# A transformer block on eight cores: the second feed-forward product on scaled f16 pairs

### Which function is being tuned?

```python
h1 = _ln(x, n1_g, n1_b)
x = _attn(h1, h1, q1, k1, v1, o1_w, o1_b, heads) + x
h2 = _ln(x, n2_g, n2_b)
x = _attn(h2, context, q2, k2, v2, o2_w, o2_b, heads) + x
h3 = _ln(x, n3_g, n3_b)
proj = h3 @ ff_w1 + ff_b1
a, g = jnp.split(proj, 2, axis=-1)
ff = a * jax.nn.gelu(g, approximate=False) @ ff_w2 + ff_b2
return ff + x
```

### Which lines change?

`w2_h`, `w2_l`, `ff_h` and `ff_l` become f16. For that `w2` and the tile's activations are scaled by powers of two that are worked out on the chip, from the maxima of `w2`, of the first weight and of its bias; the factor of the output is divided by both. ScalarE's copies take the scale along. GpSimd scales the raw value in an operation of its own, into `ff_s` for each tile, before it subtracts. Raw `w2` gets its own buffer and is loaded right behind the first weight. Its maxima are taken by VectorE in the preparation, its high part is made in step 2 and its low part in step 3.

```diff
-        w2_h, w2_l = sb("w2_h", [P, NM, D], f32r), sb("w2_l", [P, NM, D], f32r)
+        w2_h, w2_l = sb("w2_h", [P, NM, D], f16), sb("w2_l", [P, NM, D], f16)
+        raw_w2 = sb("raw_w2", [P, NM, D], f32)
...
-        ff_h, ff_l = sb("ff_h", [P, 2, N], f32r), sb("ff_l", [P, 2, N], f32r)
+        ff_h, ff_l = sb("ff_h", [P, 2, N], f16), sb("ff_l", [P, 2, N], f16)
+        ff_s = sb("ff_s", [P, 2, N], f32)
...
                 for n, (a, b) in enumerate(W2_PARTS):
                     pool.wait_ge(w2_hi.sem, w2_hi.at(0, n + 1))
-                    nc.gpsimd.tensor_tensor(w2_l[:, a:b, :], raw_w2[:, a:b, :], w2_h[:, a:b, :].bitcast(f32),
+                    nc.gpsimd.tensor_scalar(raw_w2[:, a:b, :], raw_w2[:, a:b, :], sc[:, S_W2:S_W2 + 1], None,
+                                            ALU.mult).then_inc(w2_scaled.sem, 1)
+                    pool.wait_ge(w2_scaled.sem, w2_scaled.at(0, n + 1))
+                    nc.gpsimd.tensor_tensor(w2_l[:, a:b, :], raw_w2[:, a:b, :], w2_h[:, a:b, :],
                                             ALU.subtract).then_inc(w2_lo.sem, 1)
...
             def ff_lo(m, e):
+                pool.wait_ge(ffp_done.sem, ffp_done.at(e, m + 1))
...
+                nc.gpsimd.tensor_scalar(ff_s[:, m % 2], ff_g[:, m % 2], sc[:, FS:FS + 1], None, ALU.mult).then_inc(ffs_done.sem, 1)
+                pool.wait_ge(ffs_done.sem, ffs_done.at(e, m + 1))
                 pool.wait_ge(ffh_done.sem, ffh_done.at(e, m + 1))
...
-                nc.gpsimd.tensor_tensor(ff_l[:, m % 2], ff_g[:, m % 2], ff_h[:, m % 2].bitcast(f32),
-                                        ALU.subtract).then_inc(ffl_done.sem, 1)
+                nc.gpsimd.tensor_tensor(ff_l[:, m % 2], ff_s[:, m % 2], ff_h[:, m % 2], ALU.subtract).then_inc(ffl_done.sem, 1)
...
@@ GpSimd: w2_lo_part() leaves step_first and becomes the first work of step_third
@@ ScalarE: the load of w2 goes behind the loads of w1; cut_w2() leaves step_first for step_second, after cut_w1(4)
-                    nc.scalar.activation(w2_h[:, a:b, :], raw_w2[:, a:b, :], ACT.Copy).then_inc(w2_hi.sem, 1)
+                    nc.scalar.activation(w2_h[:, a:b, :], raw_w2[:, a:b, :], ACT.Copy,
+                                         scale=sc[:, S_W2:S_W2 + 1]).then_inc(w2_hi.sem, 1)
...
-                nc.scalar.activation(ff_h[:, m % 2], ff_g[:, m % 2], ACT.Copy).then_inc(ffh_done.sem, 1)
+                nc.scalar.activation(ff_h[:, m % 2], ff_g[:, m % 2], ACT.Copy,
+                                     scale=sc[:, FS:FS + 1]).then_inc(ffh_done.sem, 1)
...
@@ TensorE, ff2
                 pe.wait_ge(ffl_done.sem, ffl_done.at(e, m + 1))
+                if e == 0 and m == 0:
+                    pe.wait_ge(w2_lo.sem, w2_lo.at(0))
...
@@ VectorE, scales_maxima, phase_c, w1_constants and step_first
+                if phase == 2:
+                    link(last)
+                    abs_max(mxm[:, S_W2:S_W2 + 1], mx_w2)
+                    last = V.scalar_tensor_tensor(mxm[:, S_FF:S_FF + 1], mxm[:, S_W1:S_W1 + 1], float(D), mx_b1,
+                                                  ALU.mult, ALU.max)
...
+                    link(abs_max(mx_b1, cvec[:, C_W1:C_W1 + 2 * NM]))
...
-                put(D3, inverse(S_W1), 1.0, 1.0)
+                put(FS, sc[:, S_FF:S_FF + 1], 128.0, sc[:, S_FF:S_FF + 1])
+                put(FS, sc[:, FS:FS + 1], 1.0, inverse(S_W1))
+                put(T0, inverse(S_FF), 1.0 / 128.0, inverse(S_FF))
+                put(D3, inverse(S_W2), 1.0, sc[:, T0:T0 + 1])
...
                 for n in range(NT):
                     reduce1(n, 0, tab["max", n][0])
+                    dve.wait_ge(w_loaded[L_W2].sem, w_loaded[L_W2].at(0))
+                    abs_max(mx_w2[:, n:n + 1], raw_w2[:, n, :])
```

More of the change, by code:

```diff
@@ L38 @@
 NC1 = 2 * FF // CW
+NS = 9
 def xattn_block(nc, t, out):
@@ L78, in xattn_block @@
         sel = sb("sel", [NC * H, NC, 3 * P], f16)
-        ones = sb("ones", [8, P], f32)
+        ones = sb("ones", [NS, P], f32)
         gs = sb("gs", [P, 3, 3], f32)
@@ L84, in xattn_block @@
         bias1, bias2, bias3 = (biases[:, k, :] for k in range(3))
-        mx = sb("mx", [P, 28 + 3 * NC1], f32)
+        mx = sb("mx", [P, 28 + 3 * NC1 + NM + 1], f32)
+        mx_w2, mx_b1 = mx[:, 28 + 3 * NC1:28 + 3 * NC1 + NM], mx[:, 28 + 3 * NC1 + NM:]
         mx_raw = sb("mx_raw", [P, 4 * 3], f32)
-        mxm = sb("mxm", [P, 8], f32)
-        mxr, mxd = sb("mxr", [8, 4], f32), sb("mxd", [8, 8], f32)
-        rp = sb("rp", [P, 8], f32)
+        mxm = sb("mxm", [P, NS], f32)
+        mxr, mxd = sb("mxr", [NS, 4], f32), sb("mxd", [NS, NS], f32)
+        rp = sb("rp", [P, NS], f32)
         sc = sb("sc", [P, 16], f32)
@@ L157, in xattn_block @@
         ps_pv, ps_t0 = ps_ff1, ps[:, 4:6, :].rearrange("p a b -> p (a b)")
-        (S_QKV, S_Q2, S_KV2, S_CTX, S_O1, S_O2, S_W1, E1, E2, D1, D2, D3, T0) = range(13)
+        (S_QKV, S_Q2, S_KV2, S_CTX, S_O1, S_O2, S_W1, S_W2, S_FF, E1, E2, D1, D2, D3, T0, FS) = range(16)
         x_loaded, xb_loaded, c_loaded = (Event(n, 16) for n in ("x_loaded", "xb_loaded", "c_loaded"))
@@ L197, in xattn_block @@
         ff1_done, gelu_done, ffp_done = Event("ff1_done", NM), Event("gelu_done", NM), Event("ffp_done", NM)
+        ffs_done = Event("ffs_done", NM)
         ffh_done, ffl_done, ff2_step = Event("ffh_done", NM), Event("ffl_done", NM), Event("ff2_step", NM)
         gelu_table, exp_table = Event("gelu_table", 1), Event("exp_table", 1)
-        table_out = {gelu_table: sb("gelu_out", [P, 1], f32), exp_table: sb("exp_out", [P, 1], f32)}
+        tables = sb("tables", [P, 2], f32)
+        table_out = {gelu_table: tables[:, 0:1], exp_table: tables[:, 1:2]}
         out_ready, out_stored = Event("out_ready", 1), Event("out_stored", 16)
@@ L345, in xattn_block @@
         raw_q2, raw_o2 = (o_raw[a][:].rearrange("p a b -> p (a b)")[:, 0:W3] for a in range(2))
-        raw_w2 = slices3(probs_flat[:, 0:NM * D], NM)
         raw_ctx = v1[:].rearrange("p k h d -> p (k h d)")[:, 0:B * J * 2 * P // P]
@@ L368, in xattn_block @@
         w1_hi, w1_lo = (Event(n, NC1) for n in ("w1_hi", "w1_lo"))
-        w2_hi, w2_lo = Event("w2_hi", 3), Event("w2_lo", 3)
+        w2_hi, w2_lo, w2_scaled = Event("w2_hi", 3), Event("w2_lo", 3), Event("w2_scaled", 3)
         w1_scaled = Event("w1_scaled", NC1)
@@ L381, in xattn_block @@
         ps_c, ps_cq2 = ps[:, 7, 480:512], ps[:, 3, 480:512]
-        ps_mt, ps_sc = ps[0:8, 6, 320:448], ps[:, 6, 480:488]
+        ps_mt, ps_sc = ps[0:NS, 6, 320:448], ps[:, 6, 480:480 + NS]
         MX_QKV, MX_Q2, MX_KV2, MX_CTX, MX_O1, MX_O2, MX_W1 = 0, 18, 24, 25, 26, 27, 28
-        PHASES = [(S_QKV, S_Q2), (S_Q2, S_W1), (S_W1, S_W1 + 1)]
+        PHASES = [(S_QKV, S_Q2), (S_Q2, S_W1), (S_W1, S_FF + 1)]
         MX_OF = {S_QKV: (0, 18), S_Q2: (18, 24), S_KV2: (24, 25), S_CTX: (25, 26), S_O1: (26, 27), S_O2: (27, 28),
@@ L609, in ff_lo @@
             def ff_lo(m, e):
+                pool.wait_ge(ffp_done.sem, ffp_done.at(e, m + 1))
+                if m >= 2:
+                    pool.wait_ge(ffl_done.sem, ffl_done.at(e, m - 1))
+                else:
+                    pool.wait_ge(ffl_done.sem, ffl_done.at(e - 1, NM - 1 + m))
+                nc.gpsimd.tensor_scalar(ff_s[:, m % 2], ff_g[:, m % 2], sc[:, FS:FS + 1], None, ALU.mult).then_inc(ffs_done.sem, 1)
+                pool.wait_ge(ffs_done.sem, ffs_done.at(e, m + 1))
                 pool.wait_ge(ffh_done.sem, ffh_done.at(e, m + 1))
@@ L630, in step_first @@
                 add_bias(0, 0)
-                w2_lo_part()
                 for n in range(1, 4):
@@ L651, in step_third @@
             def step_third():
+                w2_lo_part()
                 out_lo(0, 1)
@@ L728, in _ @@
                 act.dma_start(dst, t["w1"][:, a * 3 * CW:b * 3 * CW]).then_inc(w1_loaded[k].sem, 16)
+            act.dma_start(raw_w2[:], t["w2"].rearrange("p (m c) -> p m c", m=NM)).then_inc(w_loaded[L_W2].sem, 16)
             def spread_first_keys(e):
@@ L746, in cut_qkv @@
                     last.then_inc(cut_hi.sem, 1)
[L748 to L752, removed]
             def cut_w2():
-                act.wait_ge(w_loaded[L_W2].sem, w_loaded[L_W2].at(0))
                 for a, b in W2_PARTS:
-                    nc.scalar.activation(w2_h[:, a:b, :], raw_w2[:, a:b, :], ACT.Copy).then_inc(w2_hi.sem, 1)
+                    nc.scalar.activation(w2_h[:, a:b, :], raw_w2[:, a:b, :], ACT.Copy,
+                                         scale=sc[:, S_W2:S_W2 + 1]).then_inc(w2_hi.sem, 1)
             def cut_attn(n):
@@ L829, in load_table @@
                 act.wait_ge(loaded.sem, loaded.at(e - 1))
-                nc.scalar.activation(table_out[loaded][:], halfneg[:, 0:1], function).then_inc(loaded.sem, 1)
+                nc.scalar.activation(table_out[loaded], halfneg[:, 0:1], function).then_inc(loaded.sem, 1)
             def exps1(T, e, s):
@@ L839, in exps1 @@
                     act.wait_ge(attn_lo.sem, attn_lo.at(0, 1))
```

(16 more changed lines are left out.)

### What did one profiled run look like?

One profiled execution on the slowest core, in us unless ns is written; L12 is line 12 of the kernel. 1 busy time (PEld: TensorE's weight loads), 2 busy tenths in 40 slices (PEclk: granted clock), 3 DMA queues, 4 the chain that ended last, 5 costly groups with the idle time before them and its releaser, 6 DMA issues.

```text
span 718.0 us, 17451 instructions; the slowest of 8 cores (710.0 to 718.0 us)
## 1 busy us (share of the span) xinstructions
PE 623.8 (87%) x5954; PEld 450.2 (63%) x5954; DVE 447.7 (62%) x968; ACT 314.2 (44%) x469; POOL 182.2 (25%) x188
## 2 busy tenths in 40 slices
PE   5779875687679999999999999999999879887987
PEld 5658643344345776577657766776678558764876
DVE  3853677656877785788578857785776565332421
ACT  0223245544446236623663366236633762325232
POOL 4017004302322322232123211422131223220322
PEclk9955696688799999999999999999999999979999
DMA  8940022105112201320132113200310030001000
GB/s 238 311 154 1 6 63 62 30 6 110 38 52 70 63 28 44 71 60 29 44 74 58 29 42 85 48 28 26 88 43 28 26 57 2 29 19 21 5 19 20
DMA packets 36901, 40.02 MB, mean 56 GB/s; under 512 B 10840, under 2 KB 31872, under 8 KB 36304
## 3 DMA queue, kind: packets, MB, share of 16 engines
q1 hardware_dynamic: 34416, 29.24, 16.1%
q10 hardware_dynamic: 2400, 9.67, 4.1%
HBM read 16.50 MB, written 2.62 MB: 27 GB/s over the span
## 4 chain that ended last, share of the span: by engine, by line
PE 66%; DVE 14%; issue 7%; DMA 5%; ACT 4%; SPq 2%; POOL 1%; DVEq 0%; ACTq 0%; POOLq 0%
PE ps L1101 35%; PE ps L1331 8%; PE ps L1234 4%; PE ps L1077 4%; PE ps L1152 3%; PE ps L1246 3%; DVE m_q L1879 3%; DMA q<-m_row 2%; PE ps L1094 2%; DMA probs<-in_v 2%; PE ps L1206 2%; ACT probs L846 2%; PE ps L1195 2%; DVE o_c L1911 1%; SPq L410 1%
## 5 line engine op out<-in xcount | busy, mean ns | idle before, releaser
L1101 PE MATMUL ps<-ah,w 128*128 128x256 f16 x960 | 159.2, 280 | 4.2 <-DVE ah L1804 2.3
L616 POOL TENSOR_TENSOR ff_l<-ff_g,ff_h 128x256 fp32r<-128x256 f32 x80 | 58.6, 733 | 262.2 <-ACT ff_h L882 261.9
L1879 DVE TENSOR_REDUCE m_q<-ps 128x4 f32<-128x1024 f32 x80 | 96.0, 1218 | 30.3 <-PE ps L1152 30.0
L1101 PEld LDWEIGHTS ps<-ah,w 128*128 128x128 f16 x960 | 95.9, 100 | 26.5 <-issue 12.3
L846 ACT ACTIVATE probs<-ps,sc 128x1024 f32<-128x1024 f32 x80 | 85.6, 1110 | 45.1 <-PE ps L1195 44.9
L1101 PE MATMUL ps<-al,w 128*128 128x256 f16 x320 | 89.4, 280 | 0.0
L872 ACT ACTIVATE ff_g<-ps,cvec,sc 128x256 f32<-128x256 f32 x80 | 45.0, 563 | 96.1 <-PE ps L1101 89.6
L1930 DVE SCALAR_TENSOR_TENSOR ff_g<-ps,cvec,ff_g 128x256 f32<-128x256 f32 x80 | 38.6, 482 | 73.1 <-ACT ff_g L872 70.7
L882 ACT ACTIVATE ff_h<-ff_g 128x256 fp32r<-128x256 f32 x80 | 33.3, 416 | 92.9 <-DVE ff_g L1930 90.1
L1331 PE MATMUL ps<-w_h,ff_h 128*128 128x320 f32 x160 | 56.1, 351 | 5.6 <-POOL ff_l L616 5.6
L855 ACT ACTIVATE probs<-ps,sc 77x1024 f32<-77x1024 f32 x40 | 44.4, 1109 | 22.9 <-PE ps L1206 22.8
(11 more groups left out here) (187 smaller groups left out, 1276.8 us busy)
## 6 DMA issues: line engine op xcount, KB each, us to landing
w<-in_w ACTq DMA_DIRECT2D x3, 1152.0 KB, 24.7
o_c<-o_raw SPq DMA_DIRECT2D x16, 192.0 KB, 3.6
x_in<-in_x SPq DMA_DIRECT2D x8, 320.0 KB, 3.0
xb<-in_x SPq DMA_DIRECT2D x8, 320.0 KB, 2.9
out<-late SPq DMA_DIRECT2D x8, 320.0 KB, 2.2
q<-qk_h SPq DMA_DIRECT2D x16, 128.0 KB, 2.7
o_c<-o_raw SPq DMA_DIRECT2D x16, 128.0 KB, 3.7
q<-q_h SPq DMA_DIRECT2D x16, 128.0 KB, 2.1
```

The source lines that it names most:

```text
L616: nc.gpsimd.tensor_tensor(ff_l[:, m % 2], ff_g[:, m % 2], ff_h[:, m % 2].bitcast(f32), ALU.subtract).then_inc(ffl_done.sem, 1)
L1101: last = mm(dst, lhs, rhs, start=(n == 0), stop=(n == len(pairs) - 1))
L1879: V.tensor_reduce(m_q[0][:, :, n, :], flat[s].rearrange("p (g k) -> p g k", k=N), AX.X, ALU.max, negate=True).then_inc(max_red.sem, 1)
```

### How long did it take before?

| | before |
|---|---|
| median of 3 runs | 714.34 us (711.81 to 717.52) |
| span of the profiled execution (its slowest core) | 718.0 us |
| spans of the 8 cores | 710.0 to 718.0 us |
| TensorE busy | 623.8 us (87%) |
| VectorE busy | 447.7 us (62%) |
| ScalarE busy | 314.2 us (44%) |
| GpSimd busy | 182.2 us (25%) |
| chain of waits, through TensorE | 66% |
| chain of waits, through VectorE | 14% |
| TensorE busy, 370 to 440 us | 67.26 of 70 us, granted clock 1.00 |
| TensorE busy in `ff2` matmuls, 370 to 440 us | 11.00 us, 60 matmuls |
| TensorE busy, 40 to 80 us | 38.39 of 40 us, granted clock 0.50 |
| TensorE busy, 650 to 718 us | 54.85 of 68 us, granted clock 0.90 |

### Faster or slower?

Slower: a run takes 1.7% more time than it did.

The changed kernel took 728.73 us (727.15 to 770.95, 4 runs), against 715.88 us (711.81 to 717.52, 4 runs) for the kernel before. The ratio is 1.0173, with a 95% interval of 1.0125 to 1.0221: 1.7% slower, 12.8 us. The profiled execution took 727.15 us.

A forecast was written before the change was run, and what follows sets the result against it. The prediction took TensorE to bound the kernel in the feed-forward tiles, busy 67 of each 70 us. It summed -3 (TensorE) + 0.5 (GpSimd) + 1 (scale constants) = -1.5 us to 712.8 us, range 706 to 720.

The forecast's parts named there:

- GpSimd's added multiplication of each tile: On GpSimd, per feed-forward tile: estimated 0.7 us, low part some 0.3 us later, mostly hidden, 0.5 us lost.
- the ends of steps: Where, with the kernel's end, GpSimd's later low part was not hidden; 0.5 us counted lost for these together.
- The scale constants: On VectorE in step 2: about five small operations of 0.24 us more, the first on the chain, 1 us lost.
- The gain of TensorE: Second feed-forward product: f16 matmuls start 0.137 us apart, not 0.148; 5.3 us of TensorE time, 3 us counted.
- The reason given: Late in a step the chain leaves TensorE for VectorE's maxima, where a TensorE that is ahead only waits.
- The second weight's preparation: Removing its high and low parts from a TensorE-bound stretch gives nothing; they and ten maxima fall into idle time.
- The strongest way to be slower: GpSimd's longer chain exposed: each tile, 24 us, 738; or steps' last tiles and delayed first weight load, 8 us, 722.

### Why was the prediction wrong?

The prediction was 712.8 us, in a range of 706 to 720 us, with 0.12 for slower by over 1%. The kernel took 728.73 us, 1.7% slower.

**The main cause is GpSimd's added multiplication of each tile.** With that one operation left out (the low part then comes from the unscaled product) and all else of the change kept, the kernel took 717.61 us: 11.1 of the 12.8 us. The prediction estimated it at 0.7 us, about the subtraction's 733 ns, said that the low part would come 0.3 us later, found that hidden except at the ends of steps, and counted 0.5 us lost. This step failed, in three ways.

- *It left out what a busier GpSimd does to VectorE.* The operation pushed GpSimd's subtraction of the first tile onto VectorE's reciprocals of the softmax sums, short operations with two inputs in SBUF that last until the GpSimd operation beside them ends; the first of them came late by that, and the next two fell under the two GpSimd operations that follow. Three were held where one had been, and the longest, free 0.21 us, took 1.19 us. The second tile's product stands behind them: five of the six full steps (those in which all three layers run) lost 0.69 us between their first two tiles, the sixth 0.85 us. With all the work kept, and only tile 0's two GpSimd operations put behind the low part of the attention output, the interval between the products of the two tiles went back from 6.49 to 5.80 us and the kernel to 723.85 us in its one time. The trace of before showed the mechanism already, in a reciprocal operation of 1.12 us among neighbours of 0.21 us; it was on the chain of waits, and I didn't read it.
- *Its duration and the delay were taken too small.* The multiplication took 927 ns for the estimated 0.7 us, more than the subtraction with its two inputs (673 ns), and the low part came 0.6 us later for the foreseen 0.3 us.
- *The ends of steps cost more than counted.* There the low part of the last tile is the last to arrive, which this chain of waits shows for the sixth feed-forward batch before the change (core 3; start us, duration us):

```profile
622.01 0.49 DVE ff_g L1930
...
622.64 0.42 ACT ff_h L882
...
623.27 0.73 POOL ff_l L616
624.00 0.14 issue
624.13 1.12 PE ps L1331 x6
```

and this one after it (core 5):

```profile
631.21 0.49 DVE ff_g L1951
...
631.92 0.93 POOL ff_s L624
...
633.12 0.68 POOL ff_l L631
633.79 0.14 issue
633.93 1.76 PE ps L1342 x6
```

From the start of the product to TensorE it was 2.12 us and is 2.72 us, 0.6 us later, not 0.3. A wait of 3.27 us of TensorE ends there, for one of 2.53 us before. That the six matmuls then take 1.76 us is the granted clock, which fell to half, 1.2 GHz, during the wait (0.66 in the mean from 630 to 640 us on this core); at full clock they take 0.97 us, and in f32r 1.12 us. It isn't shown that the longer wait is what lowers it: after the change the matmuls behind this wait are slow on five of the 8 cores, and before it they are on four (1.94 us). With the multiplication left out, last product to output takes 3.31 us instead of 3.87 us: 0.56 us in most steps, which makes an estimated 4.5 us for 8 batches, and in the trace of the slowest core TensorE waits 6.2 us for low parts and not 11.0 us.

For one period it adds up: 0.69 us of held operations and 0.46 us more from the last product to the output, less 0.3 us in the rest of the period, make the 0.84 us by which 71.30 became 72.14 us. The six full steps and the ends of steps account for an estimated 8.6 us (six times 0.69 and 8 times 0.56) of the 11.1 us. The rest shows in the last three batches, where leaving the multiplication out won 6.4 us; how much of that is waiting and how much the clock was not separated, as the cores differ there by about 4 us.

**The scale constants were mis-sized.** The prediction counted about five operations of 0.24 us on the chain, 1 us. Moving four of them to step 3 brought the first feed-forward tile 2.7 us forward (one execution each, where the start varies by up to 1.6 us), and beside the kernel without the multiplication the same move was worth 3.3 us (717.61 to 714.27 us). The operations were as short as foreseen, 0.21 us at 0.32 us distance; unforeseen was the next one, 0.23 us when free, which they pushed under an operation of GpSimd and which then took 1.11 us.

**The gain of TensorE was real and smaller at the end than counted.** The matmuls start 0.136 us apart for 0.147 us in the median, which over 480 of them makes the 5.3 us of TensorE time that were forecast. The prediction let 3 us of it reach the end. With both costs out of the way the kernel took 714.27 us against 715.70 us: 1.4 us, with an interval that reaches no gain at all. The reason given, that a TensorE which is ahead waits for VectorE, fits the periods: without the multiplication, 0.1 to 0.6 us of the 0.7 us per batch (60 x 0.011) arrive.

**The second weight's preparation** (its later load, its maxima, its high and low parts) was said to cost and give nothing, and this held as far as the runs show: with the constants moved, the first tile starts at 232.3 us for 231.5 us before, less apart than the start varies.

**The strongest way to be slower** named late low parts, at every tile with 738 us or at the steps' last tiles with 722 us. Of the second, the late low parts happened and the delayed load, which it added to them, did not show; the contention of GpSimd and VectorE came on top, which no rival had.

### What carries over to other kernels?

Before an operation is added to GpSimd, look in VectorE's timeline for short operations with two SBUF inputs, or a scalar operation from SBUF to SBUF, that last several times their usual: here they marked where VectorE waits for GpSimd, and what moved GpSimd's work there was paid on VectorE, though GpSimd was busy for only 36% of the span. Ask also which tile's result is awaited last, and count an added operation's delay there, once per step (0.56 us here); it is only hidden in the tiles between. A cheaper matmul is worth what its stage's other engines let through, here 1.4 us, and the multiplication and the constants that it needed cost 11.1 and 3.3 us.

### What did the runs show of the hardware?

- GpSimd's multiplication of 128x256 f32 by one scalar per partition took 927 ns, its subtraction of two such tensors 673 ns into f16 and 733 ns into f32r. The operation with fewer inputs is the slower one.
- Putting two operations of one tile behind two independent ones on GpSimd, which was idle for 64% of the span, gained 0.67 to 0.68 us in each of the three periods measured. The Trainium skill, "SBUF — State Buffer", section "Who interferes with whom", says that the order of issue decides who is blocked. This case agrees: the same work in another order brought back the 5.80 us, and two of the three held VectorE operations took 0.22 us again.
- At full clock (2.4 GHz) a matmul of 320 columns in f32r starts 0.147 us after the one before it in the median, and in f16 0.136 us: 7% less. The weight loads changed more, from a median of 188 ns to 98 ns; no gain at the end was separated for them.
